# A reordered prologue: one load of the output matrix, recurrence weights ahead of gate weights

**Profiler page.** How to read it: one execution, slowest core, us unless ns; L and a number is a source line. 1 busy time by engine, 2 the same in 40 slices (tenths; PEclk the granted TensorE clock), 3 DMA queues, 4 the chain that set the end, 5 groups by cost and what they waited for, 6 DMA issues and landing times.

```text
span 514.9 us, 9944 instructions
## 1 busy us (share of the span) xinstructions
PE 428.7 (83%) x3394; PEld 326.8 (63%) x3394; DVE 393.8 (76%) x1218; ACT 289.9 (56%) x613; POOL 173.5 (34%) x210
## 2 busy tenths in 40 slices
PE   3598999998999723589887999997998999996970
PEld 2487888776888512457565666665885666664860
DVE  1777898789888788777468999978667999967150
ACT  2344655554465534014687999964577999962200
POOL 9146757756775750354234000001000000000532
PEclk9999999998999955579999999998999999998995
DMA  8613252243222120056670000000000000000110
GB/s 250 215 43 83 83 158 89 81 137 110 81 83 83 41 82 1 26 181 210 237 232 16 3 3 1 3 2 1 0 1 2 2 2 3 2 2 1 35 37 11
DMA packets 29913, 33.90 MB, mean 66 GB/s; under 512 B 6404, under 2 KB 25512, under 8 KB 29864
## 3 DMA queue, kind: packets, MB, share of 16 engines
q1 hardware_dynamic: 23088, 24.78, 14.6%
q0 software_dynamic: 3520, 8.40, 5.5%
q10 hardware_dynamic: 3256, 0.10, 0.4%
HBM read 19.63 MB, written 13.63 MB: 65 GB/s over the span
## 4 chain that ended last, share of the span: by engine, by line
PE 37%; DVE 14%; issue 14%; POOL 9%; ACT 5%; POOLq 1%; DVEq 0%; ACTq 0%
PE ps L911 8%; PE ps L926 5%; PE ps L898 4%; PE ps L1001 4%; PE ps L978 3%; POOL arena L499 3%; PE ps L848 2%; PE ps L867 2%; PE ps L762 2%; POOL r L508 2%; ACT arena L1207 1%; PE ps L984 1%; POOL h_parts L558 1%; POOL rq L513 1%; PE ps L852 1%
## 5 line engine op out<-in xcount | busy, mean ns | idle before, releaser
L1207 ACT ACTIVATE arena<-arena,nmax 128x511 f32<-128x511 f32 x128 | 91.5, 719 | 5.4 <-DVE nmax L1643 5.3
L1643 DVE CUSTOM_DVE_ANT_0 arena<-ps,nmask 128x511 f32<-128x511 f32 x128 | 84.8, 684 | 0.2 <-DVE nmask L1591 0.2
L911 PE MATMUL ps<-ident,arena 128*128 128x128 f32 x512 | 78.7, 276 | 3.6 <-ACT big L403 2.3
L911 PEld LDWEIGHTS ps<-ident,arena 128*128 128x128 f32 x512 | 58.7, 140 | 25.3 <-ACT arena L1207 15.1
L689 PE MATMUL ps<-wgd_hi,x_hi 128*128 128x512 f32 x128 | 51.6, 403 | 0.0
L691 PE MATMUL ps<-wgd_hi,x_lo 128*128 128x512 f32 x128 | 50.5, 394 | 0.0
L690 PE MATMUL ps<-wgd_lo,x_hi 128*128 128x512 f32 x128 | 50.3, 393 | 0.0
L898 PE MATMUL ps<-arena 96*128 96x512 bf16 x128 | 48.5, 385 | 1.9 <-DVE nmask L1591 1.1
L403 DVE COPY big<-ps 128x512 f32<-128x512 f32 x64 | 44.1, 689 | 4.8 <-PE ps L911 3.6
L499 POOL TENSOR_TENSOR arena<-arena 128x512 f32<-128x512 f32 x32 | 41.4, 1294 | 12.4 <-DVE arena L1311 10.8
L403 ACT COPY big<-ps 128x512 f32<-128x512 f32 x64 | 36.9, 577 | 8.0 <-PE ps L926 6.3
(11 more groups left out here) (243 smaller groups left out, 1005.0 us busy)
## 6 DMA issues: line engine op xcount, KB each, us to landing
arena<-in_L_attn_x SPq DMA_DIRECT2D x16, 512.0 KB, 4.6
out<-ob_sb SPq DMA_DIRECT2D x16, 512.0 KB, 3.2
w_sb<-in_L_ffn_w SPq DMA_DIRECT2D x2, 1024.0 KB, 10.3
mt_scratch<-nmask SPq DMA_DIRECT2D x8, 256.0 KB, 4.9
mt_scratch<-big SPq DMA_DIRECT2D x8, 256.0 KB, 4.4
big<-in_L_attn_Wg SPq DMA_DIRECT2D x1, 256.0 KB, 4.2
big<-in_L_attn_WD SPq DMA_DIRECT2D x1, 256.0 KB, 5.5
wqk<-in_L_ffn_wq SPq DMA_DIRECT2D x1, 256.0 KB, 7.7
```

The lines of the kernel that those rows point to most:

```text
L911: mm = pe.transpose(ps[:, 2 + u % 2, k * P:(k + 1) * P], pr[u % 4][:, k * P:(k + 1) * P], ident[:, :])
L1207: act.activation(pr[u % 4][:, 0:K - 1], sm[u % 4][:, 0:K - 1], ACT.Exp, bias=nmax[:, c, h:h + 1], scale=-1.0, accum_out=rsum[:, c, h:h + 1 ...
L1643: dve.tensor_tensor_reduce(sm[u % 4][:, 0:K - 1], ps[:, S_BANKS[u % AHEAD], 0:K - 1], nmask[b][:, c, 0:K - 1], 1.0, 3.4e38, ALU.add, ALU.m ...
```

**Starting point.**

| what | value |
| --- | --- |
| median of 3 runs | 516.37 us (516.37 to 517.21) |
| the profiled execution: its own time, its span | 516.65 us, 514.9 us |
| TensorE busy | 428.7 us, 83% of the span |
| VectorE busy | 393.8 us, 76% |
| ScalarE busy | 289.9 us, 56% |
| GpSimd busy | 173.5 us, 34% |
| tile 0, first half: transposed / copied / rest taken | 4.84 to 5.93 / 6.41 to 7.00 / 7.03 to 7.72 us |

**Task.**

```python
x = layernorm(x + attn_ref(x))            # x: 2 x 4096 x 256, float32
x = layernorm(x + ffn_ref(x))             # routed attention + MLP on the chosen 1/8 of the tokens

def attn_ref(x):                          # the part whose weights the prologue prepares
    a = tanh(einsum('bsd,nd->bsn', x, WA))      # WA, WB: 16 x 256
    b = einsum('bsd,nd->bsn', x, WB)
    g = sigmoid(einsum('bsd,ed->bse', x, Wg) + bg)
    dx = einsum('bsd,ed->bse', x, WD) + bD      # Wg, WD: 256 x 256
    h_t = a_t * h_{t-1} + b_t                   # scan over the 4096 tokens
    return einsum('bsn,en->bse', h, WC) * g + dx * (1 - g)   # WC: 256 x 16
```

**Change tried.**

- WC is loaded once, and VectorE copies it to the three column ranges (`wc_one` to `wc_raw`).
- `w_loaded` becomes three semaphores: one for WA and WB, one for Wg and WD, one for WC.
- TensorE's first weight transposes wait for WA and WB alone; the transposes of WC move behind the first `recurrence_inputs`. ScalarE's copy `wc_hi` moves behind its copies of the gate weights.
- VectorE splits WA and WB ahead of the rest of tile 0's second half.
- ScalarE does a copy of one column of `minus_half` first, with which its function table is loaded; the four bias loads move from the head of ScalarE's queue to between its two copies of tile 0.

```diff
 # SyncE
-            sp.dma_start(wraw[:, 0, :, :], Wg...).then_inc(w_loaded, 16)
-            sp.dma_start(wraw[:, 1, :, :], WD...).then_inc(w_loaded, 16)
+            sp.dma_start(wraw[:, 0, :, :], Wg...).then_inc(wgd_loaded, 16)
+            sp.dma_start(wraw[:, 1, :, :], WD...).then_inc(wgd_loaded, 16)
 # TensorE
             transposes(0, 0)
-            pe.wait_ge(w_loaded, 16 * 7)
+            pe.wait_ge(wab_loaded, 16 * 2)
             for c in range(KD):
                 for m in range(2):
-                    pe.transpose(ps[:, 2, ...], wab_raw[:, m, c * P:(c + 1) * P], ident[0:N, 0:N])
-            for h in range(2):
-                mm = pe.transpose(ps[0:HROWS, 5, h * P:(h + 1) * P], wc_raw[:, h, :], ident[:, :])
-            mm.then_inc(wt_done, 1)
+                    mm = pe.transpose(ps[:, 2, ...], wab_raw[:, m, c * P:(c + 1) * P], ident[0:N, 0:N])
+            mm.then_inc(w_turned, 1)
             transposes(0, 1)
+            pe.wait_ge(wgd_loaded, 16 * 2)
             ...
             pe.wait_ge(split_ready, KD)
             recurrence_inputs(0)
+            pe.wait_ge(split_ready, KD + 1)
+            for h in range(2):
+                mm = pe.transpose(ps[0:HROWS, 5, h * P:(h + 1) * P], wc_raw[:, h, :], ident[:, :])
+            mm.then_inc(w_turned, 1)
             for c in range(KD):
                 transposes(1, c)
-            pe.wait_ge(split_ready, 2 * KD)
+            pe.wait_ge(split_ready, 2 * KD + 1)
 # ScalarE
-            act.dma_start(wab_raw[:, 0, :], WA).then_inc(w_loaded, 16)
-            act.dma_start(wab_raw[:, 1, :], WB).then_inc(w_loaded, 16)
-            for r in range(3):
-                act.dma_start(wc_raw[:, :, r * N:(r + 1) * N], WC...).then_inc(w_loaded, 16)
-            act.wait_ge(bias_zeroed, 1)
-            for row in (BROW, BROW + 32):
-                for n, v in enumerate((bg, bD)):
-                    act.dma_start(bias_row[row:row + 1, n * D:(n + 1) * D], ...).then_inc(bias_loaded, 16)
+            act.dma_start(wab_raw[:, 0, :], WA).then_inc(wab_loaded, 16)
+            act.dma_start(wab_raw[:, 1, :], WB).then_inc(wab_loaded, 16)
+            act.dma_start(wc_one[:, :, :], WC...).then_inc(wc_loaded, 16)
+            act.wait_ge(ident_ready, 3)
+            act.copy(nb[0][:, 0:1], minus_half[:, 0:1])
+
+            def load_biases():
+                act.wait_ge(bias_zeroed, 1)
+                for row in (BROW, BROW + 32):
+                    for n, v in enumerate((bg, bD)):
+                        act.dma_start(bias_row[row:row + 1, n * D:(n + 1) * D], ...).then_inc(bias_loaded, 16)
             ...
             copy_xT(0, 0)
+            load_biases()
             copy_xT(0, 1)
-            act.wait_ge(wt_done, 1)
-            act.copy(wc_hi[:, :], ps[0:HROWS, 5, 0:D]).then_inc(wt_copied, 1)
             for c in range(KD):
-                act.wait_ge(wt_done, c + 2)
-                act.copy(wgd_hi[:, c, :], ps[:, 3 + c, :]).then_inc(wt_copied, 1)
+                act.wait_ge(w_turned, c + 2)
+                act.copy(wgd_hi[:, c, :], ps[:, 3 + c, :]).then_inc(w_hi_ready, 1)
+            act.wait_ge(w_turned, KD + 2)
+            act.copy(wc_hi[:, :], ps[0:HROWS, 5, 0:D]).then_inc(w_hi_ready, 1)
             copy_xT(1, 0)
             decays(0)
 # VectorE
             rest_of_x(0, 0)
-            dve.wait_ge(wt_done, 1)
+            dve.wait_ge(w_turned, 1)
             ...
-            rest_of_x(0, 1)
             for m in range(2):
                 ... # wab_hi, wab_lo from bank 2
+            rest_of_x(0, 1)
+            dve.wait_ge(wc_loaded, 16)
+            dve.tensor_copy(wc_raw.rearrange("p h (r n) -> p h r n", r=3),
+                            wc_one....broadcast_to((P, 2, 3, N))).then_inc(split_ready, 1)
             for c in range(KD):
-                dve.wait_ge(wt_copied, c + 2)
+                dve.wait_ge(w_hi_ready, c + 1)
                 ... # wgd_lo
             rest_of_x(1, 0)
             scan(0)
             ... # is_lo
+            dve.wait_ge(w_hi_ready, KD + 1)
             ... # wc_lo, wc_r, wc_d
```

More of the change, by code:

```diff
@@ L121, in build @@
         wc_raw = early[1][:, 6 * D:6 * D + 2 * HROWS].rearrange("p (h n) -> p h n", h=2)
+        wc_one = early[1][:, 7 * D + 2 * HROWS:7 * D + 2 * HROWS + 2 * N].rearrange("p (h n) -> p h n", h=2)
         wgd_hi, = under(("wgd_hi", [P, KD, 2 * D], F32R))
@@ L259, in build @@
         mv2 = sb("mv2", [P, C, 2])
-        w_loaded = sem("w_loaded")
+        wab_loaded = sem("wab_loaded")
+        wgd_loaded = sem("wgd_loaded")
+        wc_loaded = sem("wc_loaded")
         w2_loaded = sem("w2_loaded")
@@ L334, in build @@
         ident_ready = sem("ident_ready")
-        wt_done = sem("wt_done")
-        wt_copied = sem("wt_copied")
+        w_turned = sem("w_turned")
+        w_hi_ready = sem("w_hi_ready")
         split_ready = sem("split_ready")
@@ L411, in _ @@
             sp.dma_start(x_sb[0][:, :, :], xin_rows[0]).then_inc(x_loaded[0], 16)
-            sp.dma_start(wraw[:, 0, :, :], Wg.rearrange("(h e) d -> e h d", e=P)).then_inc(w_loaded, 16)
-            sp.dma_start(wraw[:, 1, :, :], WD.rearrange("(h e) d -> e h d", e=P)).then_inc(w_loaded, 16)
+            sp.dma_start(wraw[:, 0, :, :], Wg.rearrange("(h e) d -> e h d", e=P)).then_inc(wgd_loaded, 16)
+            sp.dma_start(wraw[:, 1, :, :], WD.rearrange("(h e) d -> e h d", e=P)).then_inc(wgd_loaded, 16)
             for u in range(1, XBUF):
@@ L692, in gates @@
                 if G == 0:
-                    pe.wait_ge(split_ready, 2 * KD + 1)
+                    pe.wait_ge(split_ready, 2 * KD + 2)
                     pe.wait_ge(const_ready, 1)
@@ L710, in _ @@
             transposes(0, 0)
-            pe.wait_ge(w_loaded, 16 * 7)
+            pe.wait_ge(wab_loaded, 16 * 2)
             for c in range(KD):
                 for m in range(2):
-                    pe.transpose(ps[:, 2, (c * 2 + m) * N:(c * 2 + m + 1) * N],
-                                 wab_raw[:, m, c * P:(c + 1) * P], ident[0:N, 0:N])
-            for h in range(2):
-                mm = pe.transpose(ps[0:HROWS, 5, h * P:(h + 1) * P], wc_raw[:, h, :], ident[:, :])
-            mm.then_inc(wt_done, 1)
+                    mm = pe.transpose(ps[:, 2, (c * 2 + m) * N:(c * 2 + m + 1) * N],
+                                      wab_raw[:, m, c * P:(c + 1) * P], ident[0:N, 0:N])
+            mm.then_inc(w_turned, 1)
             transposes(0, 1)
+            pe.wait_ge(wgd_loaded, 16 * 2)
             for c in range(KD):
@@ L1050, in _ @@
         def _(act):
-            act.dma_start(wab_raw[:, 0, :], WA).then_inc(w_loaded, 16)
-            act.dma_start(wab_raw[:, 1, :], WB).then_inc(w_loaded, 16)
-            for r in range(3):
-                act.dma_start(wc_raw[:, :, r * N:(r + 1) * N], WC.rearrange("(h e) n -> e h n", e=P)).then_inc(w_loaded, 16)
-            act.wait_ge(bias_zeroed, 1)
-            for row in (BROW, BROW + 32):
-                for n, v in enumerate((bg, bD)):
-                    act.dma_start(bias_row[row:row + 1, n * D:(n + 1) * D],
-                                  v.rearrange("(a d) -> a d", a=1)).then_inc(bias_loaded, 16)
+            act.dma_start(wab_raw[:, 0, :], WA).then_inc(wab_loaded, 16)
+            act.dma_start(wab_raw[:, 1, :], WB).then_inc(wab_loaded, 16)
+            act.dma_start(wc_one[:, :, :], WC.rearrange("(h e) n -> e h n", e=P)).then_inc(wc_loaded, 16)
+            act.wait_ge(ident_ready, 3)
[4 more added lines that the diff above has]
+                    for n, v in enumerate((bg, bD)):
+                        act.dma_start(bias_row[row:row + 1, n * D:(n + 1) * D],
+                                      v.rearrange("(a d) -> a d", a=1)).then_inc(bias_loaded, 16)
             def copy_xT(G, c):
@@ L1384, in _ @@
                                   ALU.subtract).then_inc(split_ready, 1)
+            rest_of_x(0, 1)
+            dve.wait_ge(wc_loaded, 16)
+            dve.tensor_copy(wc_raw.rearrange("p h (r n) -> p h r n", r=3),
+                            wc_one.rearrange("p h (r n) -> p h r n", r=1).broadcast_to((P, 2, 3, N))).then_inc(split_ready, 1)
             for c in range(KD):
-                dve.wait_ge(wt_copied, c + 2)
+                dve.wait_ge(w_hi_ready, c + 1)
                 dve.tensor_tensor(wgd_lo[:, c, :], ps[:, 3 + c, :], wgd_hi[:, c, :].bitcast(F32),
```

**Forecast.** The prediction took in-order TensorE, busy 52.16 of 53 us, to bound the loop. A prologue gain of 4.2 us less about 0.9 left 3.3, so 516.4 - 3.3 = 513.1 us, range 511.5 to 515.6.

**After the run.** The edit hardly moved the run time (-0.47%).

| what | before | after |
| --- | --- | --- |
| median of 12 runs each, same comparison | 517.71 us (516.37 to 519.75) | 514.77 us (513.45 to 518.48) |
| ratio of the changed kernel to the one before | | 0.9953, 95% interval 0.9931 to 0.9974 |
| profiled execution: its own time, its span | 516.65 us, 514.9 us | 516.97 us, 515.2 us |
| mean granted clock of the profiled execution | 0.934 | 0.930 |

The kernel became faster by 0.47%, some 2.4 us. Yet the profiled execution of the changed kernel is no shorter than that of the kernel before, so its trace has to show both where the time came from and where it went. The twelve runs fall into two halves by the mean granted clock: six at 0.933 or 0.934 took 513.45 to 514.16 us, six at 0.924 to 0.930 took 515.38 to 518.48 us.

What follows compares the result with a forecast made beforehand.

Steps and rivals of the forecast that it cites:

- The main cause: Prologue: TensorE turns WA and WB at about 6 us, not 9.94; first recurrence product near 10.3 instead of 14.47, 4.2 us.
- The early table load and the biases: Prologue, ScalarE: the 1.28 us table load moves ahead of tile 0's first copy, taking out some 0.4 us.
- The fear: Prologue: bias loads hold ScalarE, land after 21 us; loop starts 1.5 us late, 517.9 us; chance of slower 0.05.
- What is taken off between the first product and the output weights: Prologue: about 0.9 us off 4.2 for slow products, WC transposes and a copy, and bias loads, leaving about 3.3 us.
- The lead is kept to the end: Token loop: TensorE busy 52.16 of 53 us, in order, nothing waiting for absolute time; the 3.3 us should last.

**Why the prediction held in the prologue and missed in what was kept.**

The forecast was 513.1 us: 516.4 us less 3.3 us won in the prologue and kept to the end, with a range of 511.5 to 515.6. Measured were 514.77 us, 0.9953 of the time before (0.9931 to 0.9974). The kernel is faster because TensorE no longer waits for the third load of WC: its first weight transposes start at 5.97 us instead of 9.94. It is faster by some 2.4 us and not by 3.3, as far as its trace shows, because the first product with the output weights came 2.77 us earlier, not 3.3, and because TensorE's clock then fell behind the prologue, which took 1.58 us. That the median lies in the range is owed to the range's width: two steps of the forecast fell short, and the kernel before, at 517.71 us, was itself 1.3 us slower in this comparison than the 516.37 us from which the forecast started.

"Lead" is here how much earlier an instruction starts than the same one in the trace of the kernel before.

**The main cause: TensorE no longer stands behind the third load of WC. Right.** In the kernel before, its first weight transpose waits for seven loads and starts at 9.94 us, the last load of WC being the one that ends the wait; afterwards it starts at 5.97. The forecast put the first recurrence product at 10.3 us; it came at 10.11, against 14.47 before. With the order and the semaphores changed alone, three loads of WC kept, it came at 10.42 and the first product with the output weights at 19.38 us instead of 23.14. With 16 spare products, whose results are overwritten, put into that kernel's TensorE waits, so that the clock stayed up, the time was 0.9945 of the kernel before (0.9916 to 0.9974), about as good as the whole change. With one load of WC in the new order and the wait for all weights put back, the wait ended at 7.12 us and the output weights came at 20.13. So, in the new order, either the single load or the narrower wait takes most of the wait away, and the change does both. That the third load alone, in the old order, would do it was not run.

**The early table load and the biases: right in what they do, worth nothing by themselves.** The forecast was that the early table load takes 0.4 us out ahead of the first copy of tile 0; its fear was that the bias loads hold ScalarE or land too late. The first copy of tile 0 started 1.13 us behind the start of its transposes instead of 1.57: 0.44 us. But alone in the kernel before, with TensorE still standing behind WC until 10.10 us, the two moves gave 1.0018 of the time (0.999 to 1.0046). The fear was not borne out: the bias loads were issued from 6.08 us on, while the copy of tile 0 ran, and the instruction that reads them started at 18.80 us, 0.03 us behind the one ahead of it on VectorE.

**What is taken off between the first product and the output weights: mis-sized.** The forecast took off 0.9 us for slow products, WC's transposes and their copy, and the bias loads. From the first recurrence product to the transposes of tile 1 it took 3.08 us (10.11 to 13.19) where it had taken 1.51 (14.47 to 15.98): 1.57 us. Most is the pace of the six recurrence products, which followed each other by 0.43 us at the slow clock instead of 0.23. So 4.36 us at the first product became 2.77 at the output weights, not 3.3. This term isn't fixed: with the order changed alone the products followed by some 0.23 us from the second on, and 3.76 us were left.

The Trainium skill, in TensorE: Matmul & The Clock Gate, section What's actually happening, says that the throttled clock is the default and that activity releases it. The paces agree: 0.43 us between products soon after TensorE's start, 0.23 later.

**The lead is kept to the end: this step failed.** The argument was that the loop is bound by TensorE, in order, and that nothing in it waits for an absolute time. For the loop that held: from 33 to 122 us the lead lost only 0.1 us. But between prologue and loop the granted clock fell to 0.50 from about 23.4 to 26.8 us, behind two waits of 1.66 and 1.49 us, and of 2.78 us lead 1.20 were left at 33 us. With the spare products in the changed kernel's TensorE waits the trace has no such fall, and 3.04 of 3.14 us lead were left at 122 us. With the order changed alone and the waits left empty, the clock was low from 20.9 to 27.7 us, all ten runs had a mean clock of 0.931 or less, and the time was only 0.9977 (0.995 to 1.0003) in spite of the earliest start of all unfilled kernels. Behind the loop the step failed once more. The clock, low in both traces there, rose at 224.7 us in both, although the changed kernel was 1.25 us ahead, and half of that lead was lost by 228 us. A further fall near 246 us took 1.69 us, part of which came back near 355 us, where of the two only the trace before has a fall. The traced run of the changed kernel thus ended no earlier than that of the kernel before.

Six of twelve runs of the changed kernel have a mean granted clock of 0.930 or less, and they took 515.38 to 518.48 us; the other six took 513.45 to 514.16, 0.4 to 1.1 us above the forecast. The traced run is one of the slower six. That the fall behind the prologue is what the faster six lack is inferred: the three traces with that fall have mean clocks of 0.927 to 0.931, the five without it 0.933 or 0.934. It can't be the only cause of a low mean, as 4 of 12 runs of the changed kernel with filled waits still read 0.930.

**What stays open.** The kernel before has the same waits in front of the same instructions, 1.67 us ahead of 23.14 and 1.49 us ahead of 26.01 us, and its clock didn't fall there (granted clock 1.00 from 21 to 30 us); 3 of 53 of its runs had a mean clock of 0.931 or less. In the traces the fall went when the waits were filled, so an idle TensorE has a part in it; why it came with the earlier prologue and not with the later one isn't shown. The mean clock doesn't explain all of the scatter either: at 0.934 the runs of the kernel before lie between 516.09 and 520.08 us. The falls near 246 us in some traces and near 355 us in others, worth some 0.4 to 1.75 us each, were not tried.

**What to carry to other kernels.**

Before a semaphore counts several loads, ask which of them its waiter needs first: here one small matrix, loaded three times and needed last, held the first transposes for 4 us. An earlier start ahead of a loop is not banked until TensorE's clock is seen to hold behind it; follow the lead over the kernel before, instruction by instruction, from the prologue to the end, and compare the mean granted clock of single runs. Here two waits of some 1.5 us each, which the kernel before has as well, were followed by a fall of the clock that cost as much again (1.58 us) in the products behind them.

**What the runs showed of the hardware that was not expected.**

**A copy on VectorE waited for GpSimd.** VectorE's copy that spreads WC, 128 by 96 values, ran from 9.88 to 12.54 us, while GpSimd's fill of a 128 by 4096 tile of indices ran from 8.31 to 12.47: it ended as that one ended. In the other two traces with this copy, begun at 9.87 and 10.01 us, it ended at 12.54 as well. The subtractions queued behind it were held up, and TensorE waited 0.31 us for the transposes of WC. With three loads of WC and no copy, the same subtractions took 0.69 us each, at 10.43 and 11.29 us, in the midst of the same fill. The Trainium skill, in SBUF — State Buffer, section Who interferes with whom, says that VectorE's copies in a two-port mode and GpSimd take one pair of ports in turn, each for a whole instruction. If this copy ran in such a mode, which the trace doesn't tell, it waits by that rule for the fill's end, and the trace agrees, 12.54 against 12.47 us. A run with the copy behind the fill was not made.

**The single load has a price.** With spare products in the waits of both, the changed kernel reached the output weights at 20.01 us, the kernel with three loads and no copy at 19.63, although the first recurrence product of the former had begun 0.25 us earlier (10.10 against 10.35). In the former TensorE stood from the last of these products until the copy's end at 12.54 us, in the latter it went on at once; the wait for the copy fits most of the difference.

**The clock's low level is not written down at the start.** The granted clock reads 1.00 from 10 to 13 us in the changed kernel's trace, while its products there follow each other by 0.43 us, the pace that they have at 0.50 near 25 us. In the first stretch of this trace the pace of equal products tells the clock, the profile's column does not.

**The same wait, three starts.** In three traces of kernels that wait for all seven loads, WC ended the wait at 9.08, 9.94 and 10.10 us. The six products behind ran at the fast pace in the first two and at the slow one in the third. Against the trace of the kernel before, the middle one, the first scan came 0.87 us earlier in the first, by the earlier landing, and 1.83 us later in the third, mostly by the pace. The two others are the kernel before with spare products and with the early table load and the moved biases; how often the kernel before itself does either was not seen.
